# Token stage of a convolution, attention and mixture kernel: joints in another order, W2 matmuls issued in pairs

**Profiler page.** How to read it: one execution, slowest core, us unless ns; L and a number is a source line. 1 busy time by engine, 2 the same in 40 slices (tenths; PEclk the granted TensorE clock), 3 DMA queues, 4 the chain that set the end, 5 groups by cost and what they waited for, 6 DMA issues and landing times. The chain is left out here.

```text
span 1330.0 us, 26005 instructions; the slowest of 8 cores (1316.7 to 1330.0 us)
## 1 busy us (share of the span) xinstructions
PE 1202.2 (90%) x9169; PEld 987.6 (74%) x9169; DVE 1135.7 (85%) x4090; ACT 1041.4 (78%) x1090; POOL 700.9 (53%) x867
## 2 busy tenths in 40 slices
PE   5798889899999899899999999999988799987997
PEld 2788888888888888898989898999976333323443
DVE  7699999999989998999999998999976587878663
ACT  3798898898897988899898888999933677764554
POOL 1899987777777764544555454555543132321000
PEclk9999999999999999999999999999977699997998
DMA  1888897798999999899989789899910000002444
GB/s 34 195 231 214 221 234 235 209 224 217 220 240 214 224 218 231 211 222 229 232 221 223 186 200 234 232 237 258 243 36 1 0 1 1 1 1 65 133 138 141
DMA packets 67995, 226.31 MB, mean 170 GB/s; under 512 B 24193, under 2 KB 26331, under 8 KB 67859
## 3 DMA queue, kind: packets, MB, share of 16 engines
q1 hardware_dynamic: 67864, 224.64, 67.1%
HBM read 221.09 MB, written 3.53 MB: 169 GB/s over the span
## 5 line engine op out<-in xcount | busy, mean ns | idle before, releaser
L512 PE MATMUL t_ps<-tab,hx 112*124 112x116 f32 (+1 forms) x7200 | 844.8, 277 | 64.6 <-DVE acc L840 48.6
L512 PEld LDWEIGHTS t_ps<-tab,hx 112*124 112x124 f32 (+1 forms) x7200 | 816.0, 191 | 101.6 <-DVE acc L840 80.0
L840 DVE CUSTOM_DVE_ANT_0 t_ps<-t_ps,hy 124x261 f32<-124x261 f32 (+1 forms) x1600 | 637.1, 460 | 61.0 <-PE t_ps L512 60.5
L621 ACT ACTIVATE ab<-ab,hat_bias 112x1488 f32<-112x1488 f32 (+1 forms) x336 | 461.3, 1407 | 50.4 <-DMA ab<-px_dram 49.0
L881 POOL TENSOR_TENSOR dy<-iota_y,py 128x522 f32<-128x522 f32 x224 | 221.2, 988 | 299.3 <-DVE hx L794 299.2
L840 DVE DVE_READ_ACCUMULATOR2_ANT acc<- 124x1 f32 (+1 forms) x1600 | 223.3, 140 | 0.0
L905 POOL TENSOR_TENSOR hy<-dy,mask 128x522 f32<-128x522 f32 x224 | 213.5, 974 | 6.0 <-ACT dy L615 4.1
L794 DVE TENSOR_SCALAR hx<-ab 112x1488 f32<-112x1488 f32 (+1 forms) x224 | 207.7, 927 | 8.5 <-ACT ab L621 8.4
L629 ACT ACTIVATE hx<-ab 112x1488 f32<-112x1488 f32 (+1 forms) x112 | 147.1, 1314 | 13.1 <-PE t_ps L512 13.0
L1432 ACT ACTIVATE e<-s_ps 128x1024 f32<-128x1024 f32 x98 | 95.1, 1023 | 39.0 <-PE s_ps L1196 39.0
L611 ACT ACTIVATE dy<-dy 128x1044 f32<-128x1044 f32 (+1 forms) x112 | 108.7, 970 | 12.4 <-POOL dy L881 12.1
(11 more groups left out here) (163 smaller groups left out, 904.0 us busy)
## 6 DMA issues: line engine op xcount, KB each, us to landing
ab<-px_dram SPq DMA_DIRECT2D x192, 651.0 KB, 7.3
ab<-px_dram SPq DMA_DIRECT2D x144, 504.0 KB, 6.6
gates<-g_dram SPq DMA_DIRECT2D x28, 512.0 KB, 7.3
px_dram<-px_raw SPq DMA_DIRECT2D x4, 279.0 KB
x_in<-in_x_dram SPq DMA_DIRECT2D x6, 128.0 KB, 8.6
s_in<-samp_dram SPq DMA_DIRECT2D x6, 128.0 KB, 9.1
out_dram<-o_sb SPq DMA_DIRECT2D x6, 128.0 KB, 7.6
px_dram<-px_raw SPq DMA_DIRECT2D x3, 216.0 KB
```

The lines of the kernel that those rows point to most:

```text
L512: i = nc.tensor.matmul(t_ps[0:m, n % 2, p, 0:YC], hx[:, g % 2, first:first + m], tab[:, g * YC:(g + 1) * YC], start=True, stop=True)
L621: nc.scalar.activation(v, v, ACT.Abs, bias=hat_bias[:, 0:1]).then_inc(s_ab, 1)
L840: i = V.tensor_tensor_reduce(out=tv, in0=tv, in1=hy[0:m, g % 2, l], scale=1.0, scalar=0.0, op0=ALU.mult, op1=ALU.add, accum_out=acc[0:m, g ...
```

**Starting point.**

| what | value |
|---|---|
| time, median of three | 1329.87 us |
| profiled execution, its own time | 1331.78 us |
| its span (slowest core) | 1330.0 us |
| spans of the eight cores | 1316.7 to 1330.0 us |
| PE, DVE, ACT, POOL busy over the span | 90%, 85%, 78%, 53% |
| 1010 to 1160 us (attention): PE, DVE, ACT busy; granted clock | 135.18, 106.53, 98.49 of 150 us; 0.87 |
| 1210 to 1230 us (joint to the last pass): the same | 13.13, 15.93, 5.87 of 20 us; 0.53 |
| 1250 to 1270 us (last pass): the same | 19.27, 13.92, 11.93 of 20 us; 1.00 |

**Computes.**

```python
x = _L0_conv_ref(x, ...)                  # deformable convolution block and its MLP, (8, 56, 56, 64)
t = _to_tokens(x)                         # 3136 tokens of 64 channels in each image
t = t + _L1_attn_ref(_ln_t(t), ...)       # for each token: softmax over a 64x64 outer product of Q and K, times V
t = t + _L1_ffn_ref(_ln_t(t), ...)        # 8 experts, top-2 gates:

logits = xf @ gate_w + gate_b
probs = softmax(logits); top2_vals, top2_idx = top_k(probs, 2); cw = scatter(top2_vals, top2_idx)
for e in range(8):                        # D = 64, H = 128
    h = gelu(xf @ W1[e] + b1[e]);  out += cw[:, e, None] * (h @ W2[e] + b2[e])
```

**Modification.** At the joint into attention the last "n" norm no longer stands behind the preparation of the first group, and the first scores wait for less. At the joint into the last pass the gates of tile 0 are finished earlier on all engines, and the norm and transposes of tile 1 move into the attention loop or right behind it. In the last pass the gate steps move to other places of the eight, and `expert` is issued for two experts at a time, every second step.

```diff
-        xn = sb("xn2", [TP, 2, NT, C])
+        xn = sb("xn2", [TP, 3, NT, C])
...
-        T_AT, L_AT, O_AT, W_AT = 0, 1, 4, 5
+        T_AT, L_AT, O_AT, W_AT = 7, 0, 4, 4
# PE: n_transposes reads xn[:, 1 + b % 2] instead of xn[:, 1]; scores:
+                if n == 0:
+                    pe.wait_ge(s_tsf, NTB)
+                    pe.wait_ge(s_thf, NTB)
+                    pe.wait_ge(s_qf, 1)
+                elif k == 0 or n == 1:
                     pe.wait_ge(s_qd, q + 1)
-                if n == 0:
-                    pe.wait_ge(s_nt, NTB)
                 for r in range(4):
+                    if n == 0 and r == 2:
+                        pe.wait_ge(s_g1, 2 * NTB)
+                        pe.wait_ge(s_nt, NTB)
# PE: last pass
+            gate_transposes(0)
             sums(NU - 1)
+            hidden(0, 0)
             permute(NG - 2)
-            hidden(0, 0)
-            gate_transposes(0)
             permute(NG - 1)
+            hidden(0, 1)
+            c_transposes(1)
             for c in range(NTB + 1):
                 for e in range(E):
                     k = c * E + e
-                    if 0 <= c < NTB and e % 2 == 0 and k:
+                    if 0 <= c < NTB and e % 2 == 0 and k > 2:
                         hidden(c, e // 2)
-                    if e == T_AT and c + 1 < NTB:
-                        c_transposes(c + 1)
+                    if e == T_AT and c + 2 < NTB:
+                        c_transposes(c + 2)
...
-                    if 0 <= k - 3 < NTB * E:
+                    if e % 2 == 0 and 0 <= k - 4 < NTB * E:
+                        expert(k - 4)
                         expert(k - 3)
# ACT
+            gate_copies(0)
             A(unread[:], half_power[:, 0:1], ACT.Gelu)
-            gate_copies(0)
+            hidden_gelu(0)
+            c_copy(1)
...
-                    if e == 3 and c + 1 < NTB:
+                    if e == 1 and c + 1 < NTB:
                         gate_exp(c + 1)
# DVE: joint into attention
                 if t - 4 == NTB - 1:
+                    dve.wait_ge(s_late, LATE_CONSTS)
+                    prepare(0)
                     norm_second("n", NTB - 1)
+                    first_diagonals()
-                if t == NTB + 2:
-                    dve.wait_ge(s_late, LATE_CONSTS)
-                    prepare(0)
-                    first_diagonals()
# DVE: attention loop and last pass
                 if n == L_UNIT + 1:
                     gate_first(0)
-                if n == L_UNIT + 2:
                     gate_second(0)
...
+                if n == T_UNIT - 1:
+                    norm_first("c", 1)
+                if n == T_UNIT:
+                    norm_second("c", 1)
             collect(NU - 1)
             attend(NG - 2)
             attend(NG - 1)
-            norm_first("c", 1)
-            norm_second("c", 1)
             for c in range(NTB + 1):
                 for e in range(E):
-                    if e == 0 and 1 <= c + 2 < NTB:
+                    if e == 1 and c + 2 < NTB:
...
                         norm_first("c", c + 2)
-                    if e == 1 and 1 <= c + 2 < NTB:
+                    if e == 3 and c + 2 < NTB:
                         norm_second("c", c + 2)
-                    if e == 1 and c + 1 < NTB:
+                    if e == 0 and c + 1 < NTB:
                         gate_first(c + 1)
-                    if e == 3 and c + 1 < NTB:
+                    if e == 2 and c + 1 < NTB:
                         gate_second(c + 1)
# POOL
-                if (kind, b) == ("c", 0):
+                if (kind, b) == ("c", 1):
                     diagonal(NG - 1)
```

More of the change, by code:

```diff
@@ L1097, in token_stage @@
         s_qd = sem("qd_ready")
+        s_qf = sem("first_unit_qd_ready")
         s_sc = sem("scores_filled")
@@ L1231, in n_transposes @@
                 wait(pe, s_nt, b)
-                transposes(tr_n, xn[:, 1], columns(b)).then_inc(s_tn, 1)
+                transposes(tr_n, xn[:, 1 + b % 2], columns(b)).then_inc(s_tn, 1)
             def fc1(b):
@@ L1542, in _ @@
                     gate_exp(0)
+            gate_copies(0)
             A(unread[:], half_power[:, 0:1], ACT.Gelu)
-            gate_copies(0)
+            hidden_gelu(0)
+            c_copy(1)
             for c in range(NTB + 1):
                 for e in range(E):
-                    if 0 <= c < NTB:
+                    if 0 <= c < NTB and c * E + e:
                         hidden_gelu(c * E + e)
-                    if e == T_AT and c + 1 < NTB:
-                        c_copy(c + 1)
+                    if e == T_AT and c + 2 < NTB:
+                        c_copy(c + 2)
                     if e == 2 and c >= 1:
                         moe_copy(c - 1)
-                    if e == 3 and c + 1 < NTB:
+                    if e == 1 and c + 1 < NTB:
                         gate_exp(c + 1)
@@ L1591, in norm_second @@
                 elif kind == "n":
-                    wait(dve, s_tn, b)
-                    slot_of = 1
+                    wait(dve, s_tn, b - 1)
+                    slot_of = 1 + b % 2
                 else:
@@ L1636, in first_diagonals @@
                                         slot[:, 0].unsqueeze(2).to_broadcast([TP, 8, C]), ALU.mult)
+                    if k == 0:
+                        i.then_inc(s_qf, 1)
                 i.then_inc(s_qd, 1)
```

**Outcome.** The kernel needs nearly the same time, 0.34% less.

The changed kernel takes 1325.29 us (median of ten, 1322.39 to 1327.97) against 1330.13 us of the kernel before: a ratio of 0.9966, 95% interval 0.9954 to 0.9979. That is 4.8 us faster, where 16 were forecast, and just above the range. The profiled execution took 1327.97 us with a span of 1326.2 us; its slowest core is core 1, that of the kernel before core 5.

What follows compares the result with a forecast made beforehand. The prediction took a loop through the single gates buffer to bound the last pass at about 13.5 us a tile. Savings of 10 (last pass), 4 and 2 us (joints) summed to 16 us, giving 1314 us, between 1303 and 1325.

Steps and rivals of the forecast that it cites:

- Direction: faster: Whole kernel: predicted faster than before, at 1314 us, with chances of 0.84 faster, 0.08 within 0.2%, 0.08 slower.
- Paired W2 matmuls save TensorE about 3 us a tile: Last pass: with all eight W2 matmuls in pairs, TensorE loses about 3 us a tile and needs near 12 us.
- A loop sets the tile, at 13.5 us: Last pass: the single gates buffer makes a loop over store, spread and VectorE, bounding a tile at about 13.5 us.
- The low clock as the strongest way to the other side: Last pass: TensorE's waits bring the lower clock, about 8 us a tile more, ending near 1375 us; slower had chance 0.08.
- the term of 10 us for the last pass: Last pass: 2.1 us saved for each of five tiles, near 10 us.
- Joint into attention: 4 us: Into attention: with the last norm ahead of the diagonals, first scores start near 1041 instead of 1044.59, saving 4 us.
- Joint into the last pass: 2 us net: Into the last pass: gate rows move ahead over 5 us; tile 1's gate and a norm take part back, 2 us net.

**Why the prediction was wrong.**

**The main cause.** The new places of the gate steps put VectorE's gate chain into TensorE's own order: TensorE may not issue the W2 matmuls of a tile before it has turned the gate weights of the next. In the tile shown the copy of the last sums had ended at 1257.13 and the second gated product at 1258.49, yet the W2 work started at 1259.98, behind the transposes of 1259.51. In a tile TensorE waits 1.23 us for these weights, besides 0.70 us for ScalarE's copy of the last sums, its granted clock falls from 1.00 to 0.50, and the matmuls of the next 6.8 us take about twice as long (the bias 1.96 us instead of 1.04); ahead of the first W2 matmul of the pass it waits 5.18 us for gate weights. With all the places put back and the pairs kept, the kernel took 1314.0 us instead of 1325.3; with two matmuls added to each tile to fill the waits, the granted clock stayed at 1.00, a tile took 13.9 us instead of 17.2, and the kernel took 1317.1 us. Which of the moved steps costs most was not tried apart.

- *Direction: faster.* Right, with 4.8 us instead of 16.
- *Paired W2 matmuls save TensorE about 3 us a tile.* Right in kind. Two on different column tiles take 1.08 us at a granted clock of 1.00, one alone 1.07 in the kernel before (the 1.04 us that the forecast took for one is the bias matmul). Pairing alone, with the joints new and the gate steps at their old places, gained 8.2 us (1322.2 to 1314.0). In the tiles it was 1.8 us each (75.2 to 66.2 us over five tiles, means of cores); TensorE there waits up to 1.94 us for gated products.
- *A loop sets the tile, at 13.5 us.* A loop did, at 17.2 us. At full clock it would take about 13.8 us, an estimate (17.2 less half of the 6.8 us at the low clock), so the size was near. But it runs elsewhere: the forecast had it through store and spread of the gates, with 4.2 us on VectorE. The gates came 4 us early (their DMA issued at 1244.65, 6.2 us to landing, the first product at 1255.30). The loop goes from TensorE's gate matmul (1251.71) through 7.1 us on VectorE, now with `gate_first` in it (1252.37 to 1259.46), back to TensorE's transposes and through its W2 work to the next gate matmul (1268.82).
- *The low clock as the strongest way to the other side, 8 us a tile and 8 in 100.* This is the step that failed, and with it the term of 10 us for the last pass, which priced TensorE at full clock. The forecast had a tile either wholly at the low clock or not at all. The waits had the size that it named (some 2 us; 0.70 and 1.23). In fact two fifths of a tile ran at the low clock (6.8 of 17.2 us), and this part lay inside the loop: about 3.4 us a tile. So the last pass from tile 1 to tile 6 took 75.0 us, as before (74.7), and none of the 10 us came. With the two matmuls added to each tile and the clock kept (1.00 instead of 0.83 in 1250 to 1270 us), this stretch took 64.1 us: there the 10 us are.
- *Joint into attention: 4 us.* Right, as far as one execution of each shows: from the last convolution matmul to the first scores 65.5 us before, 61.5 with the new joints alone, 62.0 in the changed kernel, as means over cores that differ by 3 to 7 us.
- *Joint into the last pass: 2 us net.* Wrong in sign. With the old loop behind it the joint gains 4.4 us from the last scores up to the bias matmul of tile 1 (37.0 to 32.6); with the new places it loses 3.0 (40.0). That lies ahead of the first W2 matmul of the pass: from the end of the last scores to the bias matmul of tile 0 it is 18.7 us before, 14.5 with the new joints alone, 22.2 in the changed kernel. The gates of tile 0 are 10 us earlier, but `gate_first` of tile 1 stands ahead of tile 0's first product on VectorE, and the transposes of tile 1's gate weights ahead of tile 0's first W2 matmul on TensorE, which waits 5.18 us. With single W2 matmuls at the new places, where this bias matmul comes ahead of these transposes, the 22.2 us are 18.0.

The three parts by medians: joints −7.8 us, pairs −8.2, new places +11.3, together −4.7 where −4.8 was measured (the interval of the joints alone, 0.9921 to 0.996, still overlaps that of the whole change). By the mean core instead of the slowest, over all executions, they are −7.7, −10.6 and +14.0. How the 11.3 divide between the first tile and the clock was not tried apart. The segments of one execution each put the first tile at 7.9 us (32.1 against 40.0) and the tiles behind it at 8.8 (66.2 against 75.0), with 1.1 back at the end, on means of cores and not on the slowest.

**What to carry to other kernels.**

Here steps of a chain moved earlier in an engine's program put what stands behind them on that engine under the chain's wait: the first W2 matmul of the pass came behind 5.18 us of waiting for the gate weights of another tile. Ask of each engine what stands behind a step while it waits. When work is taken off TensorE, price the wait that appears in its place twice, as idle time and as matmuls that follow it at a lower clock: in the changed kernel 1.93 us of waits in a tile and, an estimate from half of 6.8 us, another 3.4 us. Read from the trace whether the clock falls; behind the 0.73 us in each tile of the kernel before it stayed at 1.00. Change the amount of work and its order in separate runs: here one gained 8 us and the other lost 11, and the sum looked like little.

**What was not expected of the hardware.**

In the changed kernel TensorE's granted clock fell behind two waits of 0.70 and 1.23 us, with 1.1 us of matmuls between them, from 1.00 to 0.50 for some 6.8 us (a 512-column bias matmul 1.96 us instead of 1.04), in three tiles one after the other. In the fourth the second wait was only 0.43 us, and the clock fell all the same (a pair 1.98 us instead of 1.08). Where the two waits were filled with matmuls that compute nothing of use, 2.1 us a tile, the tile became 3.3 us shorter. The kernel before, with one wait of 0.73 us a tile, kept the clock at 1.00 (1240 to 1290 us). With the pairs at the old places, waits of 0.29 and 0.50 us left the matmuls that followed at their full speed (1.08 us a pair), and waits of 1.94 and 1.80 us in the next tile did not (1.97 us for a single W2 matmul instead of 1.07).
